# Attention tail on Trainium2: splitting one group's context product among the last scores, moving two PSUM copies to VectorE, and reordering the front transposes

### What is the reference?

```python
x = x + 0.5 * ffn(layernorm(x))         # ternary weights, two hidden 512 layers, gelu
x = x + attn(layernorm(x))
x = x + 0.5 * ffn(layernorm(x))

def attn(x):                            # x: [8, 512, 128], 16 heads of 8
    h = rms_norm(x) * norm1_w
    q, k, v = heads(h @ wq.T), heads(h @ wk.T), heads(h @ wv.T)
    q, k = rope(q), rope(k)
    scores = where(causal, q @ k.T / sqrt(8), -inf)
    ctx = softmax(scores) @ v
    y = x + ctx @ wo.T
    h2 = rms_norm(y) * norm2_w          # the "inner" feed-forward
    p1 = h2 @ w1.T
    return y + (silu(p1) * (h2 @ w3.T)) @ w2.T
```

### What was edited?

Seven edits, all in the last group's scores and in the front:

1. The context of group 2 is no longer one block behind unit 5 of group 3. Key block 0 is done behind unit 3, key block 1 behind unit 6, key blocks 3 and 2 behind unit 9, the last one.
2. Its copy out of bank 7 goes from ScalarE (behind the exponential of unit 7) to VectorE (`dve_context`).
3. The copy of the last turned maxima ("mT" 3) goes from ScalarE to VectorE.
4. The two halves of group 3's context swap banks: half 0 now goes into bank 4, which VectorE zeroes, and no longer waits for the copy of group 2's context. Half 1 goes into bank 7.
5. The transposes of half 0 come directly behind those of group 2, ahead of key blocks 0 and 1 of half 1; "cT 0" comes ahead of key blocks 3 and 2 of half 1.
6. "wo 0" and its filler come ahead of "last ctxT 1". On ScalarE the copy of "cT 0" comes ahead of the copy of half 1, and on VectorE the sum with "wo 0" ahead of the division of half 1.
7. The copies of the two halves count on a semaphore of their own, and "cT 0" waits for the last exponential, since it takes a bank that the scores used.

```diff
+LAST_CONTEXT_AT = {3: KEY_ORDER[0:1], 6: KEY_ORDER[1:2], NU - 1: KEY_ORDER[2:]}
...
-    uses += [(("mT", 2), "act", 0), (("ctxT", 0), "dve", 1), (("mT", 3), "act", 0), (("ctxT", 1), "dve", 1)]
+    uses += [(("mT", 2), "act", 0), (("ctxT", 0), "dve", 1), (("mT", 3), "dve", 0), (("ctxT", 1), "dve", 1)]
...
-    uses += [(("last ctxT", 0), "dve", 0), (("cT", 0), "act", 2), (("last ctxT", 1), "dve", 1)]
-    return uses + [(("wo", 0), "dve", 3), (("cT", 1), "dve", 5), (("wo", 1), "dve", 6)]
+    uses += [(("last ctxT", 0), "dve", 0), (("cT", 0), "act", 2), (("wo", 0), "dve", 3)]
+    return uses + [(("last ctxT", 1), "dve", 1), (("cT", 1), "dve", 5), (("wo", 1), "dve", 6)]
...
-        LAST_CTX_BANK = [CTX_BANK, 4]
+        LAST_CTX_BANK = [4, CTX_BANK]
...
-        def pe_group_context(pe, c):
-            if c > 0:
+        def pe_group_context(pe, c, keys=KEY_ORDER):
+            if c > 0 and keys[0] == KEY_ORDER[0]:
                 pe.wait_ge(ctx_read, c)
-            for key in KEY_ORDER:
+            for key in keys:
                 last = pe_context(pe, c, key)
-            last.then_inc(ctx_done, 1)
+            if keys[-1] == KEY_ORDER[-1]:
+                last.then_inc(ctx_done, 1)
...
+        def dve_context(dve, c):
+            M.wait_filled(dve, ("ctxT", c - 2))
+            dve.wait_ge(ctx_done, c + 1)
+            v.tensor_copy(ctxs[:, c % 2], psum[:, CTX_BANK, :]).then_inc(ctx_read, 1)
+
+        def dve_q(dve, name, c):
+            M.wait_filled(dve, (name, c))
+            v.tensor_copy(qT[:, c], M.bank((name, c))).then_inc(M.read["dve"], 1)
...
-                        if u == MT_BEFORE and c + 1 < NG:
+                        if u == MT_BEFORE and c + 1 < NG - 1:
                             act_q(act, "mT", c + 1)
...
-                        if c > 0 and u == CONTEXT_READ_AT:
+                        if 0 < c < NG - 1 and u == CONTEXT_READ_AT:
                             act_context(act, c - 1)
                 act_last_context(act, 0)
                 act_table(act, ACT.Silu)
+                act_cT(act, 0)
                 act_last_context(act, 1)
-                act_cT(act, 0)
...
                     dve_max_parts(dve, c)
+                dve_q(dve, "mT", NG - 1)
                 X.wait_read(dve, (NG - 1, max_units(NG - 1)[-1]))
-                v.memset(psum[:, LAST_CTX_BANK[1], :], 0.0).then_inc(v_zeroed, 1)
-                for c in range(1, NG - 1):
-                    dve_group_ctxT(dve, c)
+                v.memset(psum[:, LAST_CTX_BANK[0], :], 0.0).then_inc(v_zeroed, 1)
+                dve_group_ctxT(dve, 1)
+                dve_context(dve, NG - 2)
+                dve_group_ctxT(dve, NG - 2)
                 dve_last_ctxT(dve, 0)
+                dve_attn(dve, 0)
                 dve_last_ctxT(dve, 1)
-                dve_attn(dve, 0)
...
-                        if c > 0 and u == CONTEXT_AT:
+                        if 0 < c < NG - 1 and u == CONTEXT_AT:
                             pe_group_context(pe, c - 1)
+                        if c == NG - 1 and u in LAST_CONTEXT_AT:
+                            pe_group_context(pe, c - 1, LAST_CONTEXT_AT[u])
...
                 c = NG - 1
-                pe.wait_ge(ctx_read, c)
+                pe.wait_ge(v_zeroed, 1)
                 for key in range(NTH):
                     last = pe_context(pe, c, key, LAST_CTX_BANK[0], 0, SH)
                 last.then_inc(ctx_done, 1)
                 pe_ctxT(pe, c - 1)
-                pe.wait_ge(v_zeroed, 1)
+                pe_last_ctxT(pe, 0)
                 for key in KEY_ORDER[:2]:
                     pe_context(pe, c, key, LAST_CTX_BANK[1], SH)
-                pe_last_ctxT(pe, 0)
+                pe.wait_ge(exps, NU * NG)
+                pe_cT(pe, 0)
                 for key in KEY_ORDER[2:]:
                     last = pe_context(pe, c, key, LAST_CTX_BANK[1], SH)
                 last.then_inc(ctx_done, 1)
-                pe_cT(pe, 0)
+                pe_wo(pe, 0)
+                pe_keep_clock(pe, "cT 0", LAST_CTX_BANK[0])
                 pe_last_ctxT(pe, 1)
-                pe_keep_clock(pe, "cT 0")
-                pe_wo(pe, 0)
                 pe_keep_clock(pe, "wo 0")
```

More of the change, by code:

```diff
@@ L662, in build @@
         scores, exps, masks = sem("scores"), sem("exps"), sem("masks")
-        ctx_done, ctx_read = sem("ctx_done"), sem("ctx_read")
+        ctx_done, ctx_read, last_ctx_read = sem("ctx_done"), sem("ctx_read"), sem("last_ctx_read")
         recips, cT_hi = sem("recips"), sem("cT_hi")
@@ L957, in act_last_context @@
             act.wait_ge(ctx_done, c + 1 + j)
-            act.activation(ctxs[:, c % 2, cols], psum[:, LAST_CTX_BANK[j], cols], ACT.Copy).then_inc(ctx_read, 1)
+            act.activation(ctxs[:, c % 2, cols], psum[:, LAST_CTX_BANK[j], cols], ACT.Copy).then_inc(last_ctx_read, 1)
+        def dve_context(dve, c):
[5 more added lines that the diff above has]
+            v.tensor_copy(qT[:, c], M.bank((name, c))).then_inc(M.read["dve"], 1)
         def pe_ctxT(pe, c):
@@ L968, in pe_last_ctxT @@
             bank = M.pe_take(pe, ("last ctxT", j), SH)
-            pe.wait_ge(ctx_read, NG + j)
+            pe.wait_ge(last_ctx_read, j + 1)
             for i in range(NTH):
```

### What does the profiler show before the change?

The page is one execution under the profiler, slowest core; times in us unless marked ns, Lnnn a source line. Parts: engine busy times, 40 slices in busy tenths (PEclk is TensorE's granted clock), DMA queues, the critical chain, the costliest instruction groups (busy, mean ns, idle before and its releaser), DMA issues.

```text
span 143.6 us, 3252 instructions; the slowest of 8 cores (142.8 to 143.6 us)
## 1 busy us (share of the span) xinstructions
PE 131.2 (91%) x926; PEld 98.2 (68%) x926; DVE 81.9 (57%) x209; ACT 88.5 (62%) x196; POOL 35.8 (25%) x64
## 2 busy tenths in 40 slices
PE   4999799999889999999999999697699988999992
PEld 1358499999745565767567564445399767999992
DVE  1629885563496699989948901023664777453011
ACT  4027898742467799488838669563352249997420
POOL 6317650000448070015105133221300115200000
PEclk9999999999999999999999999999999999999999
DMA  3968005611100000000000000000000000000002
GB/s 85 206 223 264 31 5 104 165 63 22 56 0 2 0 7 0 0 0 5 2 0 0 0 5 0 0 5 0 2 0 5 0 0 7 5 5 0 5 0 73
DMA packets 2612, 4.84 MB, mean 34 GB/s; under 512 B 672, under 2 KB 1056, under 8 KB 2592
## 3 DMA queue, kind: packets, MB, share of 16 engines
q1 hardware_dynamic: 2448, 4.56, 11.9%
q10 hardware_dynamic: 144, 0.01, 0.1%
HBM read 4.30 MB, written 0.26 MB: 32 GB/s over the span
## 4 chain that ended last, share of the span: by engine, by line
PE 76%; ACT 10%; DVE 5%; issue 5%; POOL 1%; DVEq 0%; ACTq 0%; POOLq 0%
PE psum L413 22%; PE psum L901 9%; PE psum L447 8%; PE psum L935 7%; PE psum L727 6%; PE psum L861 5%; ACT wide L846 5%; PE psum L301 4%; PE psum L310 3%; PE psum L834 3%; PE psum L863 2%; ACT place L334 1%; PE psum L250 1%; PE psum L964 1%; ACT qT L840 1%
## 5 line engine op out<-in xcount | busy, mean ns | idle before, releaser
L413 PE MATMUL psum<-wide,h 128*128 128x256 f32 x256 | 31.8, 285 | 1.4 <-DVE place L357 1.3
L413 PEld LDWEIGHTS psum<-wide,h 128*128 128x128 f32 x256 | 31.0, 191 | 2.1 <-issue 2.0
L870 DVE TENSOR_REDUCE neg_max<-psum 128x1 f32<-128x384 f32 (+3 forms) x44 | 25.7, 636 | 4.4 <-PE psum L863 3.9
L912 ACT ACTIVATE place<-psum 128x512 f32<-128x512 f32 x40 | 22.2, 616 | 9.5 <-PE psum L901 9.3
L861 PE MATMUL psum<-wide,qT 128*128 128x512 f32 (+1 forms) x44 | 18.1, 427 | 0.6 <-ACT qT L840 0.4
L901 PE MATMUL psum<-qT,wide 128*128 128x384 f32 (+2 forms) x64 | 17.9, 356 | 0.3
L923 POOL TENSOR_SCALAR_AFFINE_SELECT place<-place 128x512 f32<-128x512 f32 x16 | 10.0, 635 | 31.6 <-ACT place L912 31.6
L727 PE MATMUL psum<-zero 128*128 128x512 bf16 x50 | 15.5, 446 | 2.0 <-DVE ones L1168 2.0
L183 POOL TENSOR_TENSOR ln_factor<-ln_base,exponent 128x2 f32<-128x2 f32 x8 | 5.6, 694 | 32.2 <-DVE ln_base L163 31.9
L437 ACT ACTIVATE hy<-psum,scales 128x256 f32<-128x256 f32 x16 | 7.6, 475 | 9.1 <-PE psum L413 8.9
L901 PEld LDWEIGHTS psum<-qT,wide 128*128 128x128 f32 x64 | 10.3, 192 | 3.1 <-issue 2.8
(11 more groups left out here) (114 smaller groups left out, 210.0 us busy)
## 6 DMA issues: line engine op xcount, KB each, us to landing
raw_h<-in_ffn_h SPq DMA_DIRECT2D x4, 512.0 KB, 5.1
raw_w<-in_ffn_w SPq DMA_DIRECT2D x2, 256.0 KB, 4.0
place<-in_attn_w SPq DMA_DIRECT2D x2, 256.0 KB, 3.5
x<-in_x SPq DMA_DIRECT2D x1, 256.0 KB, 3.0
w<-in_ffn_w SPq DMA_DIRECT2D x1, 256.0 KB, 3.1
wa<-in_attn_qkvo SPq DMA_DIRECT2D x1, 256.0 KB, 4.2
iw<-in_attn_w SPq DMA_DIRECT2D x1, 256.0 KB, 4.0
out_x<-x SPq DMA_DIRECT2D x2, 128.0 KB, 1.7
```

What stands on the lines that cost most here:

```text
L413: last = pe.matmul(bank, w[:, k, cols], self.b.H[:, j, src, k, dp], start=(k == 0 and dp == HI), stop=(k == KC - 1 and dp == LO))
L870: v.tensor_reduce(neg_max[:, c % 2, i, r0:r0 + n], seen, AX_X, ALU.max, negate=True).then_inc(X.read["dve"], 1)
L912: act.activation(PT[:, c % 2, u], psum[:, score_bank(n), :], ACT.Exp, scale=SCALE).then_inc(exps, 1)
```

### How long did it take before?

| | us |
|---|---|
| median of 3 runs | 145.3 (144.78 to 145.37) |
| the profiled execution, its own time | 145.12 |
| its span, slowest core (core 4) | 143.6 |
| span of the fastest core | 142.8 |
| TensorE busy | 131.2 (91%) |
| ScalarE busy | 88.5 (62%) |
| VectorE busy | 81.9 (57%) |
| GpSimd busy | 35.8 (25%) |

### What happened to the run time?

The edit hardly moved the run time (-0.45%).

| | before | after |
|---|---|---|
| median time | 145.29 us | 144.66 us |
| ratio of the two | | 0.9955, 95% interval 0.9946 to 0.9964 |
| slowest span of a run, median of the runs | 143.70 us | 142.70 us |
| mean span of all cores and runs | 143.07 us | 142.09 us |
| time less slowest span, median (range) | 1.55 us (1.50 to 1.59) | 1.91 us (1.86 to 1.96) |

The change makes the kernel 0.65 us faster (0.45%), inside the range of 143.6 to 145.0 and short of the forecast of 144.3 by 0.36. Two of the 16 runs of the changed kernel were slow ones, with one die at a lower granted clock (155.57 and 156.19 us); the ratio, the rows on spans and all numbers of the experiments leave such runs out, and the median of the changed kernel without them is 144.64. The three lower rows say where the missing part of the gain is.

A forecast was written before the change was run, and what follows sets the result against it. TensorE, 76% of the span, was taken to bound the kernel. A 1.67 us lead, less waits of 0.2 and 0.27 and some 0.25, left 1.0: 145.12 to 144.1, plus 0.2 for the median, 144.3; range 143.6 to 145.0.

The forecast's parts named there:

- The relay: Last group's scores: TensorE's context block starves ScalarE for 1.46 us, then ScalarE's late copy makes TensorE wait 1.09 us.
- The measure: The last start of "cT 1" on TensorE's chain, forecast to move from 98.91 to 97.92.
- some 0.5: In the front, the new order gives back about 0.5 us of the scores' gain, by waits before "cT 0" and "cT 1".
- a difference of 0.3: Copy of group 2's context: on ScalarE, behind the last exponential, it would end at 92.5, 0.3 later than on VectorE.
- priced at nothing: Moving the last maxima's copy off ScalarE brings group 2's two exponentials 0.48 forward but not group 3's: no gain.
- Banks are no limit: Scores of group 3: unit 4 comes at 88.15 and needs unit 0's exponential, done at 87.3, so no wait.
- The forecast charged 1.09: Start of group 3's scores on TensorE: four single units take 1.09, to 87.24, at 0.82 / 3 = 0.27 each.
- its 1.30: In the front, "last ctxT 1" to "cT 1" takes 1.30 start to start, no longer covered by "wo 0".
- all of the 1.0 comes through: Behind "cT 1": its chain still ends last, so the whole 1.0 us comes off the profiled execution's 145.12.
- The first: Rival: VectorE's delays ahead of "cT 0" lose the lead in the front; gain 0.4 or a little more, 144.8; chance 0.27.
- The second: Rival: the whole lead stays, the 0.24 hand-overs being partly TensorE's load of weights; 143.7; chance 0.12.
- The third: Rival: short stops in the front drop TensorE's clock from 2.4 to 1.2 GHz; 146.5 to 148.7; chance 0.05.

The follow-up runs named there:

- half0_in_bank7: The changed kernel with half 0 of the last context back in bank 7, waiting for VectorE's copy of group 2's context: 145.51 us, ratio to before 1.0020.
- scores_only: The changed kernel with the front's old order, banks as in that order, and only the new scores and copies kept: 144.73 us, ratio to before 0.9959.
- copy_on_act: The changed kernel with the copy of group 2's context back on ScalarE, behind the last exponential: 144.40 us, ratio to before 0.9939.
- mt_on_act: The changed kernel with the copy of the last turned maxima back on ScalarE: 144.63 us, ratio to before 0.9953.
- before_dve_plus5: The kernel before with five long fulfilled waits added to VectorE's list: 145.98 us, ratio to before 1.0053.
- mt_on_dve_alone: The kernel before with only the copy of the last turned maxima moved from ScalarE to VectorE: 145.21 us, ratio 0.9996.
- cover_cT: The changed kernel with group 2's context copy on ScalarE and key block 3 of half 1 ahead of "cT 0": 144.49 us, ratio to before 0.9954.
- early_keys: As cover_cT, with the last part of group 2's context and its copy one unit earlier: 144.53 us, ratio to before 0.9958.
- front_only: The kernel before with only the front in the new order; scores, banks and copies as before: 145.46 us, ratio 1.0014.
- before_act_plus5: The kernel before with five long fulfilled waits added to ScalarE's list, ahead of its copy of half 0: 145.54 us, ratio to before 1.0027.

### Why was the prediction right, and where it was not?

**The relay was read rightly, and its sum is in part luck.** Against the numbers of the forecast, with the 0.09 by which the profiled core is ahead: the last exponential ends at 91.94 (91.92 was forecast), half 0 at 92.28 (92.25), VectorE's copy takes 0.69 (0.69), "cT 0" starts at 94.63 (94.65), "cT 1" at 97.78 (97.92). The waits are 0.27 and 0.25 (0.2 and 0.27). The stretch is 0.96 shorter (1.0).

Inside it sizes cancel. The pieces of group 2's context took 0.98, 0.77 and 0.82 in place of 0.91, 0.68 and 0.69, so VectorE's copy started at 91.71 and not at 91.51; but half 0 took 0.66 behind them in place of 0.84, and the hand-over behind the copy 0.14 in place of 0.24. The measure was off, too. The 98.91 of before is the point where the chain goes over to "cT 1" from the filler, 0.23 before its end, while the forecast of 97.92 is the start of a whole piece of 0.41. By the ends the forecast was 99.14 - 98.33 = 0.81, and 0.94 was measured.

**Edit 4** carries it, together with the split: half0_in_bank7 shows 0.91 of the 0.96 lost without it. **Edits 5 and 6** give back 0.40 up to the end of "cT 1", where some 0.5 was worked out. In the stretch only 0.02 of it is left, and in time nothing that can be told (144.64 against 144.73), because scores_only meets the pause of 0.40 behind "cT 1". **Edit 2** was judged by a difference of 0.3 between the two engines' queues; copy_on_act shows 0.04.

**Edit 3 was mis-sized.** It was priced at nothing and is worth 0.39 at the end of "cT 1" (98.76 - 84.16 = 14.60 in mt_on_act, against 14.21) and 0.26 in the stretch. The step that failed is "Banks are no limit": it looked at unit 4 alone. Units 2 and 3 wait for the banks of group 2's last two exponentials, and those had been behind the copy. Group 3's first exponential did come earlier, too: it ended at 87.34 before and at 87.08 after, with the same 0.09 added. The chain of before shows the wait, in a row of the fourth unit that the prediction did not use:

```profile
86.15 0.82 PE psum L901 x3
...
86.99 0.47 PE psum L901
87.46 0.03 issue
```

The four single units took 1.31 there. The forecast charged 1.09, from the first row alone, and so had taken out 0.22 of the wait unawares; the run has 0.93. That is why the sum did not suffer from the price of nothing. The wait of 0.46 before "cT 1" is in the forecast, inside its 1.30; but the chain comes to it through VectorE's sum with "wo 0", which the prediction left out of that way.

**The step that made the number 0.36 too good** is "all of the 1.0 comes through", in the sum against the profiled execution: 145.12 less 1.0, with the 1.5 us outside the span taken as fixed. They are not. The changed kernel has 1.91 there, and before_dve_plus5 shows that five more entries in VectorE's list alone do that. copy_on_act, with one copy and its two waits less on VectorE, has 1.56 and is 0.24 us faster by the medians although its spans are no shorter. mt_on_act lies between, at 1.78. What the chip does in that time the profile doesn't show. That it hangs on the length of VectorE's list is shown; why is open, and the last section has what the traces say for one reason.

**Rivals.** The first (lead lost in the front, 144.8) has the nearer time, but not for its reason: VectorE's three steps took what was forecast (0.69, 0.65 and 0.53). The second fell, since "cT 1" did wait. The third fell: in the profiled execution the granted clock stayed at 0.999 to 1.000 on all cores, with the three short waits in place.

### What carries over to other kernels?

Here a bank of its own for the first work behind a copy was worth 0.91 us, and the choice of the engine for the copy 0.04: ask what may run while the buffer is read out. When a copy moves to another engine, ask which banks its old engine now leaves earlier, and look at every unit that waits for one of them, not only at the first. A gain of under 1 us has to be read in spans and in times apart, since instructions moved between lists shift pauses of 0.3 to 0.4 us that belong to no work. Count the entries of each engine's list, waits included, to see on which instruction such a pause falls.

### What did the runs show of the hardware that was not expected?

- The time outside the slowest span is steady within 0.1 us for one kernel, and differs between kernels that do the same work: 1.55 us, and 1.92 with five fulfilled waits more in VectorE's list; 1.54 with the same five in ScalarE's. One more semaphore does nothing to it (1.55).
- VectorE's list has a pause of about 0.40 us which the chain calls "issue" and whose place moves with the length of the list: in front of the normalising of half 0 in scores_only, the changed kernel, half0_in_bank7 and before_dve_plus5, in front of VectorE's part of the next transposed input (L266) in mt_on_dve_alone, copy_on_act, cover_cT and early_keys, and nowhere on this part of the chain in before, front_only and mt_on_act. In the changed kernel it is nearly covered: the two starts around it are 0.46 apart (99.57 and 100.03), in cover_cT without it 0.34.
- Counted in the traces, waits included, the instruction behind this pause is the 316th of VectorE's list in each of these eight kernels. In before and front_only the 316th is L1023, off the chain, also with 0.40 of idle time ahead of it; in mt_on_act it is a wait that lasts longer than the pause. In front of the 60th VectorE sat idle for about 0.46, and ScalarE for 0.32 in front of its 188th. Just behind such a place the trace has a load of 8192 bytes that no engine's list asks for. In scores_only it comes at 100.74 (the pause ends at 100.09), in copy_on_act at 102.58 (101.92); with the columns of the earlier trace rows:

```profile
100.25:100.75 0.50, 0.03 (x1) 0.06 (x2) 0.32 (x2) 0.20 (x2) 0.14 (x1) 1.00 0.07 16
102.50:103.00 0.50, 0.34 (x3) 0.37 (x4) 0.50 (x3) 0.00 (x0) 0.00 (x0) 1.00 0.05 16
```

  The profile calls the kind of these loads "instruction". Each profiled core has seven of this size within its span: three follow entries 60, 188 and 316 of VectorE, three the same entries of ScalarE, the seventh is probably GpSimd's. So the pause goes with the start of a new block of 128 instructions; that it is the supply of instructions fits all 14 kernels, while the step that costs the time is not seen. In before_act_plus5 ScalarE's 316th entry is an instruction on the way to L413, again with 0.32 of idle time ahead of it, which fits the 0.26 lost there.
- The next such place on VectorE would be entry 444. The traced list ends at 431 in before, front_only and before_act_plus5 (1.53 to 1.57 us outside), at 433 in mt_on_dve_alone, copy_on_act, cover_cT and early_keys (1.53 to 1.57), at 434 in mt_on_act (1.78), and at 436 in the changed kernel, scores_only, half0_in_bank7 and before_dve_plus5 (1.90 to 1.93). That fits one more pause, in what VectorE does behind its last traced instruction, but that time is not traced and this is not shown. ScalarE's traced lists end between 376 and 386, far from 444, so before_act_plus5 does not show that VectorE differs from ScalarE in this.
